# A two-layer transformer on one core: from loops over head groups, layer by layer, to one written-out sequence over blocks of both layers

### Which function is being tuned?

```python
x = x + attn0(layernorm(x))   # rotary with angles pos * inv_freq * exp(log_scale[head]); softmax; @ w_o
x = x + ffn0(layernorm(x))    # gelu(x @ bin(w1).T + b1) @ bin(w2).T + b2, hidden 512
                              # bin(w) = mean(|w|, per row) * sign(w)
x = x + attn1(layernorm(x))   # rotary with base 10000; softmax; @ W_o.T
x = x + ffn1(layernorm(x))    # (silu(x @ (w_gate/127).T) * (x @ (w_up/127).T)) @ (w_down/127).T, hidden 384
```

### Which lines change?

The whole program is laid out by a plan in Python instead of loops. The attention of both layers becomes a list of units (layer, block, group of heads), in the order layer 0 blocks 0 to 3, then layer 1 blocks 0 to 3. One maxima step and one exp step stand at each numbered position. A unit's exp steps start five positions or more after its last maxima step. Everything else (norms, projections, rotation, output projection, feed forward, weights) is a side job at a fixed position beside the two streams; at the two positions of a feed forward's hidden layer the exp stream rests. The rest of the differences:

- steps of at most 256 columns are merged: two heads share one bank and one ACT or DVE instruction
- a maximum is held in two bfloat16 terms instead of three; its turned copy out of PSUM is made by ACT instead of DVE
- q and k are projected with rows as columns, rotated by one DVE multiply, an add and a split into three terms (on POOL but for the first q), and stacked by 24 DMAs a block instead of PE transposes and ACT copies
- angles, cosines, row normalisation and the binarising of weights go to POOL, but for the first blocks; the root is a power on POOL
- the ring of probabilities holds three steps instead of four; q and k are read by both streams from one array, without copies for each group

```diff
-FIRST = [sum(TPB * (q + 1) for q in range(b)) for b in range(NB + 1)]
-STEPS = FIRST[NB]
-LEAD = 20
-HEAD = STEPS - LEAD
+Q_TERM, K_TERM = (0, 0, 0, 1, 1, 2), (0, 1, 2, 0, 1, 0)
+ORDER = [(0, 0), (0, 1), (0, 2), (0, 3), (1, 0), (1, 1), (1, 2), (1, 3)]
+UNITS = [(l, b, g) for l, b in ORDER for g in range(NG)]
+STEPS = [(n, t) for n, (l, b, g) in enumerate(UNITS) for t in range(TPB * (b + 1))]
+LEAD = 5
 LAG = 2
-NSLOT = 16
-S_BANKS, E_BANKS, O_BANK, X_BANK = 0, 4, 6, 7
-AT_BANKS, WO_BANKS = (0, 1, 2, 4), (3, 3, 3, 5)
-TURNING = (4, 5, 7)
...
+PRSTEPS = 3
+GATES = 1
...
+def exp_merged(n, t):
+    return BLK - exp_step(n, t)[1] <= BLK // 2
...
+FIXED = {
+    -1: [("stats", 0, 0), ("angle", 0, 0), ("norm", 0, 0, 0), ("sin", 0, 0), ("xt", 0, 0, 0), ("angle", 0, 1),
+         ("cos", 0, 0), ("q", 0, 0), ("k", 0, 0), ("qs", 0, 0), ("ks", 0, 0), ("v", 0, 0), ("kload", 0, 0),
+         ("qload", 0, 0), ("sin", 0, 1), ("cos", 0, 1), ("stats", 0, 1), ("norm", 0, 1, 0), ("angle", 0, 2),
+         ("angle", 0, 3)],
+    0: [("xt", 0, 1, 0)],
+    1: [("q", 0, 1), ("qs", 0, 1), ("qload", 0, 1)],
+    3: [("k", 0, 1), ("ks", 0, 1), ("kload", 0, 1)],
+    4: [("v", 0, 1), ("sin", 0, 2), ("sin", 0, 3)],
+    5: [("cos", 0, 2), ("cos", 0, 3)],
+    9: [("stats", 0, 2), ("norm", 0, 2, 0)],
+    12: [("xt", 0, 2, 0)],
+    13: [("q", 0, 2), ("qs", 0, 2), ("qload", 0, 2)],
+    15: [("k", 0, 2), ("ks", 0, 2), ("kload", 0, 2)],
+    16: [("v", 0, 2)],
+    17: [("stats", 0, 3), ("norm", 0, 3, 0)],
+    18: [("wprep",)],
+    20: [("xt", 0, 3, 0)],
+    21: [("q", 0, 3), ("qs", 0, 3), ("qload", 0, 3), ("turn", 0), ("turn", 1)],
+    23: [("k", 0, 3), ("ks", 0, 3), ("kload", 0, 3)],
+    24: [("v", 0, 3)],
+    25: [("turn", 2), ("turn", 3)],
+    26: [("turn", 4), ("turn", 5)],
+    40: [("angle", 1, 0)],
+    43: [("angle", 1, 1)],
+    46: [("angle", 1, 2)],
+    49: [("angle", 1, 3)],
+    53: [("sin", 1, 0)],
+    55: [("cos", 1, 0), ("cos", 1, 1)],
+    57: [("cos", 1, 2), ("cos", 1, 3)],
+}
+E_REST = {54}
+FIRST_PREP1, FIRST_FFN = 60, 28
...
+def plan():
+    side = defaultdict(list)
+    for p, jobs in FIXED.items():
+        side[p] += jobs
+    m_at, e_at, pv_at, rest = {}, {}, {}, set(E_REST)
+    m_end, e_end = {}, {}
+    free = 26
+    late_k = False
+    waiting = []
+    p = mi = ei = 0
+    last = len(STEPS)
+    while ei < last or waiting or p < max(side):
+        if mi < last:
+            m_at[p] = STEPS[mi]
+            n, t = STEPS[mi]
+            mi += 1
+            if t == TPB * (UNITS[n][1] + 1) - 1:
+                m_end[n] = p
+                side[p].append(("msplit", n))
+                side[p + 1].append(("maxt", n))
+        if ei < last and p not in rest:
+            n, t = STEPS[ei]
+            if n in m_end and p >= m_end[n] + LEAD:
+                e_at[p] = STEPS[ei]
+                pv_at[p + LAG] = STEPS[ei]
+                ei += 1
+                if t == TPB * (UNITS[n][1] + 1) - 1:
+                    l, b, g = UNITS[n]
+                    side[p + LAG].append(("keep", n))
+                    side[p + LAG + 1].append(("out", n))
+                    if g == NG - 1:
+                        e_end[l, b] = p
+                        side[p + LAG + 2].append(("at", l, b))
+                        side[p + LAG + 3].append(("proj", l, b))
+                        waiting.append((p + LAG + 3, "ffn", l, b))
+                        if (l, b) == (0, 3) and late_k:
+                            side[p + 1].append(("kload", 1, 2))
+        for todo in list(waiting):
+            at, what, l, b = todo
+            if at > p or free > p or p < (FIRST_FFN if what == "ffn" else FIRST_PREP1):
+                continue
+            if what == "prep" and b == 3 and (0, 3) not in e_end:
+                continue
+            waiting.remove(todo)
+            if what == "ffn":
+                side[p].append(("norm", l, b, 1))
+                side[p + 3].append(("xt", l, b, 1))
+                side[p + 4].append(("up", l, b, 0))
+                side[p + 5].append(("up", l, b, 1))
+                rest |= {p + 4, p + 5}
+                side[p + 7].append(("down", l, b))
+                if l == 0:
+                    waiting.append((p + 8, "prep", 1, b))
+                free = p + 6
+            else:
+                side[p].append(("norm", l, b, 0))
+                side[p + 3].append(("xt", l, b, 0))
+                side[p + 4] += [("q", l, b), ("qs", l, b), ("qload", l, b)]
+                side[p + 6] += [("k", l, b), ("ks", l, b)]
+                if b != 2 or (0, 3) in e_end:
+                    side[p + 6].append(("kload", l, b))
+                else:
+                    late_k = True
+                side[p + 7].append(("v", l, b))
+                free = p + 8
+        p += 1
...
+            t, s = T12[kind], SPL[kind]
+            if no >= 1:
+                before = previous(TERM_NO[kind], job)
+                eng.wait_ge((q_loaded if kind == "qs" else k_loaded)[before[1:]], 16 * 2 * PARTS)
+            eng.wait_ge(m_read, M_USE[kind[0], l, b] + 1)
+            link(eng.tensor_tensor(t[:, 0, :], t[:, 0, :], t[:, 1, :], ALU.add))
+            eng.tensor_copy(s[:, 0, :], t[:, 0, :]).then_inc(terms[kind], 1)
+            eng.wait_ge(terms[kind], 3 * no + 1)
+            link(eng.tensor_tensor(t[:, 1, :], t[:, 0, :], s[:, 0, :], ALU.subtract))
+            eng.tensor_copy(s[:, 1, :], t[:, 1, :]).then_inc(terms[kind], 1)
+            eng.wait_ge(terms[kind], 3 * no + 2)
+            eng.tensor_tensor(s[:, 2, :], t[:, 1, :], s[:, 1, :], ALU.subtract).then_inc(terms[kind], 1)
...
+            def load_rows(kind, dst, which, term_of, done):
+                no = TERM_NO[kind][(kind,) + which]
+                for term in range(3):
+                    sp.wait_ge(terms[kind], 3 * no + term + 1)
+                    for n in range(PARTS):
+                        if term_of[n] == term:
+                            for e in range(2):
+                                at = HALF * e + DH * n
+                                sp.dma_start(dst[at:at + DH, :, :], SPL[kind][HALF * e:HALF * (e + 1), term, :])\
+                                  .then_inc(done, 16)
...
+            for p in POSITIONS:
+                e_now, m_now, pv_now = E_AT.get(p), M_AT.get(p), PV_AT.get(p)
+                for turn in range(2):
+                    if e_now and (turn == 0 or not exp_merged(*e_now)):
+                        for pair in ((0, 1) if exp_merged(*e_now) else (turn,)):
+                            scores(*e_now, pair)
+                    if m_now and (turn == 0 or not max_merged(*m_now)):
+                        maxima(*m_now, (0, 1) if max_merged(*m_now) else (turn,))
+                    if pv_now:
+                        product(*pv_now, turn)
+                for job in SIDE[p]:
+                    if job[0] == "maxt":
+                        turn_max(job)
...
+            def exps(n, t):
+                s = STEP_NO[n, t]
+                w = BLK - exp_step(n, t)[1]
+                if s >= PRSTEPS:
+                    act.wait_ge(pv_done, s - PRSTEPS + 1)
+                slot = s % PRSTEPS * HG
+                for i in range(2 if exp_merged(n, t) else HG):
...
+            def binarise():
+                pool.wait_ge(ld_w, 16 * 10)
+                for w in (WGT[:, :], WUT[:, :], WDT[:, :, :].rearrange("p c n -> p (c n)")):
+                    link(pool.tensor_scalar(w, w.bitcast(I32), float(np.float32(1.0 / 127.0)), 0.0, ALU.mult, ALU.add))
+                pool.wait_ge(alpha_ready, 2)
+                for n, (s, red) in enumerate(((W1T[:, :].rearrange("p (c n) -> p c n", c=C0), P),
+                                              (W2T[:, :, :].rearrange("p c n -> p (c n)").unsqueeze(1), HID0))):
+                    c = s.shape[1]
+                    al = AL[:, n, 0:c]
+                    g1 = HT[:, 0, :].rearrange("p (c n) -> p c n", c=c)
+                    g2 = HT[:, 1, :].rearrange("p (c n) -> p c n", c=c)
+                    link(pool.tensor_scalar(al, al, 1.0 / red, None, ALU.mult))
+                    link(pool.tensor_scalar(g1, s, 0.0, None, ALU.is_gt))
+                    link(pool.tensor_scalar(g2, s, 0.0, None, ALU.is_lt))
+                    link(pool.tensor_tensor(g1, g1, g2, ALU.subtract))
+                    link(pool.tensor_tensor(g1, g1, al.unsqueeze(2).broadcast_to([P, c, 512 // c]), ALU.mult))
+                    link(pool.tensor_tensor(g1, g1, s, ALU.subtract))
+                    link(pool.tensor_tensor(s, s, g1, ALU.add))
...
+            for p in POSITIONS:
+                if E_AT.get(p) in DIAG_NO:
+                    mask(*E_AT[p])
+                for job in SIDE[p]:
+                    if job[0] == "msplit":
+                        split_max(job[1])
+                    if job[0] == "norm":
+                        if job != ("norm", 0, 0, 0):
+                            root(job)
+                        if job not in NORM_BY_DVE:
```

(209 more changed lines are left out.)

1383 lines of the change are left out of this document (591 added, 792 removed).

### What did one profiled run look like?

One profiled execution on the slowest core, in us unless ns is written; L12 is line 12 of the kernel. 1 busy time (PEld: TensorE's weight loads), 2 busy tenths in 40 slices (PEclk: granted clock), 3 DMA queues, 4 the chain that ended last, 5 costly groups with the idle time before them and its releaser, 6 DMA issues.

```text
span 1142.8 us, 26910 instructions
## 1 busy us (share of the span) xinstructions
PE 1021.6 (89%) x9253; PEld 405.2 (35%) x9253; DVE 850.9 (74%) x1212; ACT 740.9 (65%) x1539; POOL 188.9 (17%) x424
## 2 busy tenths in 40 slices
PE   1766999999999899998976689999899998999988
PEld 1541233333333233334654323333223332333346
DVE  7789687995898588854578879788756986886153
ACT  2751477785877587775457237787646775878852
POOL 4430101211020102012033210112110201121000
PEclk9875599998999799989998659999958998999989
DMA  3121010200111020000002201021101110100001
GB/s 97 29 57 29 11 27 23 58 21 21 39 38 30 11 58 20 2 2 1 1 1 57 57 1 24 16 58 30 28 5 39 39 30 15 55 21 2 2 1 38
DMA packets 36572, 31.12 MB, mean 27 GB/s; under 512 B 4960, under 2 KB 36320, under 8 KB 36448
## 3 DMA queue, kind: packets, MB, share of 16 engines
q1 hardware_dynamic: 35632, 29.31, 9.7%
q10 hardware_dynamic: 816, 0.08, 0.1%
HBM read 2.76 MB, written 1.05 MB: 3 GB/s over the span
## 4 chain that ended last, share of the span: by engine, by line
PE 74%; DVE 11%; ACT 8%; issue 5%; DMA 1%; ACTq 0%; SPq 0%; POOLq 0%; POOL 0%; DVEq 0%
PE ps L604 27%; PE ps L586 17%; PE ps L558 13%; DVE max_parts L728 6%; ACT work L837 5%; PE ps L562 4%; PE ps L1064 3%; PE ps L1074 2%; PE ps L687 2%; PE ps L671 1%; PE ps L616 1%; PE ps L1016 1%; DVE x_norm L349 1%; ACT q_and_k_all L860 1%; DVE ln_var L328 1%
## 5 line engine op out<-in xcount | busy, mean ns | idle before, releaser
L837 ACT ACTIVATE work<-ps 128x512 f32<-128x512 f32 (+3 forms) x1280 | 606.4, 533 | 281.0 <-PE ps L586 268.0
L728 DVE TENSOR_REDUCE max_parts<-ps 128x2 f32<-128x1024 f32 (+3 forms) x640 | 655.9, 1059 | 154.0 <-PE ps L562 136.3
L604 PE MATMUL ps<-work,v_group 128*32 128x256 f32 (+1 forms) x4864 | 382.5, 389 | 1.3 <-POOL work L946 1.3
L586 PE MATMUL ps<-q_group,k_group 64*128 64x512 bf16 (+3 forms) x1280 | 265.7, 374 | 27.1 <-issue 13.1
L558 PE MATMUL ps<-q_and_k_group_max 32*128 32x512 bf16 (+3 forms) x1280 | 245.4, 382 | 35.6 <-DVE max_parts L728 33.3
L586 PEld LDWEIGHTS ps<-q_group,k_group 64*128 64x128 bf16 x1280 | 72.6, 93 | 275.1 <-ACT work L837 192.5
L946 POOL TENSOR_SCALAR_AFFINE_SELECT work<-work 128x512 f32<-128x512 f32 x128 | 81.8, 639 | 424.3 <-ACT work L837 424.0
L604 PEld LDWEIGHTS ps<-work,v_group 128*32 128x32 f32 x4864 | 98.4, 111 | 117.9 <-issue 90.0
L558 PEld LDWEIGHTS ps<-q_and_k_group_max 32*128 32x128 bf16 x1280 | 60.7, 92 | 180.0 <-DVE max_parts L728 87.0
L562 PE MATMUL ps<-causal_b,ident_b 128*128 128x128 bf16 x512 | 78.1, 238 | 0.0
L687 PE MATMUL ps<-ident_b,work 128*128 128x128 bf16 x512 | 45.0, 268 | 16.4 <-ACT work L903 16.4
(11 more groups left out here) (129 smaller groups left out, 582.9 us busy)
## 6 DMA issues: line engine op xcount, KB each, us to landing
q_and_k_group_max<-q_and_k_all SPq DMA_DIRECT2D x128, 64.0 KB, 2.0
k_group<-q_and_k_all SPq DMA_DIRECT2D x64, 128.0 KB, 2.4
q_group<-q_and_k_all SPq DMA_DIRECT2D x32, 256.0 KB, 2.5
q_group<-neg_max_rows SPq DMA_DIRECT2D x128, 3.0 KB
x_res<-in_L_attn_x SPq DMA_DIRECT2D x4, 256.0 KB, 5.2
out_x<-x_res SPq DMA_DIRECT2D x4, 256.0 KB, 2.3
w_t<-in_L_ffn_w SPq DMA_DIRECT2D x2, 256.0 KB, 5.5
w_qkv_sb<-in_L_attn_w_qkv SPq DMA_DIRECT2D x1, 192.0 KB, 4.6
```

Source lines behind the costliest of these rows:

```text
L586: pe.matmul(PS[:, turning_bank(s, "exp", j), 0:BLK - q0], K2[rows, j, kt * P:(kt + 1) * P], Q2[rows, j // 2, BLK * b + q0:BLK * (b + 1)], ...
L604: last = pe.matmul(PS[VW * j:VW * (j + 1), O_BANK, lo:hi], VG[:, kt, j, :], PR[:, (4 * s + j) % NSLOT, lo - q0:hi - q0], start=(kt == 0 an ...
L728: dve.tensor_reduce(MX[:, c, q, 2 * pair:2 * pair + 2], PS[:, S_BANKS + 2 * pair:S_BANKS + 2 * pair + 2, 0:w], AX.X, ALU.max)\
L837: act.activation(PR[:, e % NSLOT, 0:BLK - q0], PS[:, turning_bank(s, "exp", j), 0:BLK - q0], ACT.Exp, scale=SCALE).then_inc(e_done, 1)
```

### How fast was the old version?

| | before |
|---|---|
| time, median of 3 | 1133.09 us |
| profiled execution | 1144.57 us, span 1142.8 us |
| mean granted PE clock | 0.895 |
| PE busy | 1021.6 us (89%) |
| DVE busy | 850.9 us (74%) |
| ACT busy | 740.9 us (65%) |
| POOL busy | 188.9 us (17%) |
| instructions | 26910 |
| chain that ended last | PE 74%, DVE 11%, ACT 8%, issue 5% |

### What was expected?

The attention streams on DVE, ACT and PE, about equally full, were taken as the bound. Opening 45, exp steps 816 less 20, positions without maxima or exp 80, side jobs 40, end 25: 986, taken as 985 us, range 915 to 1045.

### Faster or slower?

Slower: a run takes 2.1% more time than it did.

The changed kernel takes 1156.77 us (median of 4, 1155.55 to 1158.6), the kernel before beside it 1135.91 us (median of 4). One of those four took 1284.78 us and counts as a slow run, so the comparison goes by the other three, with a median of 1133.09 us: the ratio is 1.021, with a 95% interval of 1.0145 to 1.0275. The change is about 2% slower, not 13% faster.

What follows compares the result with a forecast made beforehand.

Steps and rivals of the forecast that it cites:

- the stretches outside the two streams: Opening without exp until about 100 us, and 520 to 620 us (feed forward 0, layer 1 preparation): removed, work moved beside the streams.
- side jobs on DVE and ACT beside the streams, about 40 us net: Work moved from the removed stretches onto nearly full engines: part returns as longer positions, about 40 us net.
- the opening: Start of the kernel until the first maxima: about 45 us, with one block prepared instead of four.
- Positions without an exp: About 20 positions in which only maxima run and 17 in which exp rests: some 80 us.
- The 320 positions with an exp: Exp steps of both layers: 320 x 2.55 us = 816 us, less an estimated 20 us for merged narrow steps.
- The end: Last feed forward and store: 25 us.
- POOL: Risk: masks of 635 ns stand behind chains of 5 to 17 POOL instructions (3 to 11 us); 20 us allowed in the range.
- The rate of a position: Average attention step, narrow ones included: 2.55 us, from about 70 steps in the 180 us from 300.
- The way to the other side: POOL chains and coupled PE order make positions wait, 3.3 us each: about 1200 us in all; slower by over 1%: 0.04.

### Why was the prediction wrong?

**The main cause.** The forecast was 985 us, because the stretches outside the two streams (opening, feed forward 0 with the preparation of layer 1, end) would go and their work would come back at "about 40 us net". The stretches went, 171 us of them. But the streams took 183 us longer: 854 us with exps before, 1037 us after. PE was already full in the streams before (826 of 854 us busy), and about 124 us of its other work moved into them, with one order for all of it; PE busy time there rose by 106 us. With bfloat16 operands for the projections and feed forwards alone, some 85 us less work for PE, the changed kernel took 1094.26 instead of 1156.77 us, 62.5 us less; the same edit in the kernel before gave 24 us, of 61 us less work. The second part, about as large, is POOL, whose side jobs stand in front of masks and terms that PE needs: with these jobs alone cut to a few columns the kernel took 1099.54 us, 57 us less, with a somewhat higher granted clock (0.91 against 0.889). Both edits together gave 1036.57 us (one run), 120 us less, the sum of the two. Either edit alone brings the time 3% below the kernel before.

**The step that failed** is "side jobs on DVE and ACT beside the streams, about 40 us net". The prediction had said one paragraph earlier that PE is as full as DVE and ACT, and then priced the side work by DVE and ACT only. PE's side work, 189 us before and 188 us after, wasn't in the sum. One row of the page would have warned of it: PE was busy 1021.6 of 1142.8 us, idle 121 us, and the forecast took away 148 us. The busy time is no fixed amount, though: the changed kernel's PE is busy 973.1 us, while its lines add up to as much as before (about 190 us of side work in both, 986 and 995 us of the streams), so more matmuls of different lines overlap. Even so that leaves 12 us of idle time in 985.

Term by term, the opening was put at 45 us and took 52. Positions without an exp were put at 37 with 80 us; there were 30, and they took 129 us, with the side jobs in them. The 320 positions with an exp were put at 836 us, the 40 us of side jobs included, and took 942 us. The end was put at 25 us and took 32.

**POOL** was named as the risk, but with too small a price: 20 us against 57 us measured. Two sizes were off. Its chains were priced at 635 ns an instruction, the mask's; those with two tensor inputs of 512 columns take 1.04 to 1.31 us and the comparisons of the binarising 1.50 us, so that the preparation of the weights kept POOL 19 us and not 11. And the first positions were taken as if nothing held them: 16 narrow exp steps and 12 positions of maxima only lasted from 52 to 184 us, 132 us. With the POOL jobs cut short they still took 111 us, so POOL is only part of that. The Trainium skill, in "PSUM — Partial Sum Buffer", section "Engine vs sequencer instructions", says that the queues of ScalarE, VectorE and GpSimd are strictly first in, first out, and that matmuls start and complete in program order; the trace agrees, with a mask of 0.64 us that stood behind 19 us of other work on POOL and a PE that held 16.75 us for it with scores for other steps behind.

**The rate of a position** was taken as 2.55 us, from one window of 180 us of the kernel before and from all ACT instructions in it. Over both its stages with exps it is 2.67 us (854 us for 320 steps), 38 us more in the sum. In the changed kernel the stretch from 897 to 1017 us (44 positions) has 2.72 us, a stretch of full steps 2.2 us, and the mean from the first maxima to the last exp is 3.06 us (1071 us for 350 positions).

**What held.** First maxima at 52 us (45 forecast), 32 us after the last exp (25 forecast). The way to the other side was named in kind (POOL's chains and PE's single order make positions wait) and given a chance of 4%; its 3.3 us a position is more than the 3.06 us that came, and the time reached 1157 and not 1200 us.

**What stays open.** With both costs made light the kernel still took 1036.57 us, 52 us above the forecast. In that trace PE is busy about 91 us with what is left of the side work (half of it transposes), and the first 28 positions still last 106 us. PE is idle 35 us in these, 12.8 us of it in one piece before the first exp, for which the trace names no cause, and 8.4 us for the DMA that brings the turned maxima. No run separated these.

### What carries over to other kernels?

Before work is moved beside a stream, add up for each engine what the stream and the work need, PE too, and take the largest sum as a first estimate of the floor: here the fullest engine was idle 121 us, and a forecast that saved 148 us needed a reason for the rest. Work that moves from a stage where engines wait for each other into a stage where one engine hardly waits may get dearer: of what the same edit spared PE, 0.73 came back as time beside the streams and 0.39 in the stages of before, with the clock not ruled out.

A slack engine isn't free for side work if it also serves the stream in order: what counts is the longest chain in front of the stream's next instruction, here 19 us against a slack of two positions. Split such a chain over positions, or place it where that engine serves nothing.

Count the activation table loads before functions are mixed: without the positions that keep exp apart from gelu and silu there were 14 loads more, of 1283 ns each, and the kernel took 20 us longer.

### What did the runs show of the hardware that was not expected?

- POOL against DVE, 128 rows: an add or subtract of two float32 tensors of 512 columns took 1.16 to 1.31 us on POOL (1.26 in the binarising), and 0.69 to 0.72 us on DVE in the kernel before. The Trainium skill, in "GPSIMD Engine Reference", section "Elementwise — side-by-side cycle accounting", has a ratio of 1.96 for a float32 tensor_tensor add with N = 2048; here it is about 1.8. Subtracting and multiplying by two numbers of each row, 128 columns, took 792 ns on POOL and 342 ns on DVE in the same kernel, and one `pow` on POOL over 4 columns took 1046 ns where a multiply took 198 ns.
- Up to 314 us the granted PE clock of the changed kernel was 0.73 to 0.76 of full speed, against 0.93 to 0.96 from there to the last maxima: means of the two levels, 1.2 GHz (0.50) and 2.4 GHz (1.00). PE had been idle for 92 of the first 184 us. With POOL light the clock was 0.81 and 0.89 in the two windows between the same positions, so a part of the 57 us may be the clock's; no run separated it. The run with bfloat16 operands had 0.859 in its profiled execution and came 62.5 us lower all the same.
